# Two graph-attention layers: fewer pairs mixed in f32, a longer lag behind the logits, and reordered start and end

### Which function is being tuned?

```python
def reference(x, adj, W0, b0, W1, a1):            # cut to what matters
    h = maximum(layernorm(x), 0)
    hw = h[None] * W0[:, None]                    # W0: 4 x 128, b0: 4
    e = leaky_relu(einsum('knd,md->knm', hw, h) + b0[:, None, None], 0.2)
    alpha = where(adj == 1, e[0], -9e15)          # 2, 3, 4 take e[1], e[2], e[3]
    x = x + softmax(alpha, -1) @ h
    h = maximum(layernorm(x), 0)
    hW = h @ W1
    s = (hW @ a1[:128])[:, None] + (hW @ a1[128:])[None, :]
    e = where(adj > 0, where(s > 0, s, 0.2 * s), -9e15)
    return x + elu(softmax(e, 1) @ hW)
```

### Which lines change?

Every eighth pair instead of every fourth is mixed in f32 behind the first chunk, LAG is 4 instead of 3, and three of the eight odd conversions of a chunk go from VectorE to ScalarE. h^T is scaled by the root of |w0| where it is kept, so that the other factor of the logits is the same two halves times a sign (one VectorE instruction a chunk in place of one ScalarE and two VectorE ones). The small w0 loads go to the queue behind the first load of x, more turns of the identity go through TensorE at the start, and the last chunk mixes its last four steps block by block and closes, finishes and stores each block of 128 rows by itself.

```diff
...
-LAG = 3
+LAG = 4
 AHEAD = 4
-WHOLE = 4
+WHOLE = 8
+ACT_ODD = (3, 7, 13)
 ROUND = 2
 EARLY_SUMS, KEEP_BASE0 = 13, 14
-WARM_UP = 14
-JOIN_G, HIGH_G, LOW_G = 7, 8, 12
-CLOSE, MAKE_U = 3, 9
-TURN_U, KEEP_U, PROJECT, KEEP_HW = 9, 14, 13, 1
-KEEP_ST, TURN_ST, KEEP_ROWS, STORE_S, SCALE_ROWS = 2, 5, 8, 6, 9
+WARM_UP, KEEP_WARM = 24, 6
+LAST_PAIRS = 4
+FLIP_G = 12
+CLOSE, MAKE_U = 4, 9
+TURN_U, KEEP_U, PROJECT, KEEP_HW = 8, 14, 12, 1
+KEEP_ST, TURN_ST, KEEP_ROWS, STORE_S, SCALE_ROWS = 2, 4, 8, 6, 9
 FILL, TABLE_HIGH, TABLE_LOW = (10, 11), (12, 13), (14, 15)
...
+            return "act" if p % 2 == 0 or p % K in ACT_ODD else "dve"
+
+        def converted_by(name, p):
+            return sum(converter(n) == name for n in range(p + 1))
+
         def wait_converted(eng, p):
-            if p < K:
...
+            sp.dma_start(w0all[:, 0, :], w0[0:1, :].to_broadcast([P, D])).then_inc(w0_landed, 16)
+            sp.dma_start(w0T[:, 0:1], w0[0:1, :].rearrange("k d -> d k"), allow_slow_non_contiguous=True).then_inc(w0_landed, 16)
+            sp.dma_start(bias0[:, :], b0.rearrange("(a k) -> a k", a=1).to_broadcast([P, KINDS])).then_inc(w0_landed, 16)
...
                 load_maskT(g)
+            for j in range(CB):
+                sp.wait_ge(res_made, C + j)
+                sp.dma_start(out[cols((C - 1) * CB + j), :], u[:, j, :]).then_inc(last_stored, 16)
             outside = load_flag(sp)
...
                 nc.tensor.transpose(to[0:2 * CB, CW:CW + P], st[:, slots(c), :].rearrange("p t i -> p (t i)"),
                                     ident[:, :]).then_inc(st_turned, 1)
 
-            def warm_up():
-                for n in range(WARM_UP):
+            def keep_going(turns):
+                for n in range(turns):
                     nc.tensor.transpose(accs[0][:, cols(n % CB)], ident[:, :], ident[:, :])
 
             pe.wait_ge(ident_set, 4)
-            warm_up()
+            keep_going(WARM_UP)
...
 
-            def mix1(c, q):
+            def mix1(c, q, pairs):
                 for j in range(CB):
...
                         mix1_opening(c, q)
                     else:
-                        mix1(c, q)
+                        mix1(c, q, pairs)
                     if c == 1 and q == K - ROUND:
                         sum_oks()
...
                 act.wait_ge(h_turned, g + 1)
-                nc.scalar.activation(hT_hi[:, cols(g, CW)], turned_to(g), ACT.Copy, accum_out=h_part[:, g:g + 1]).then_inc(hT_high, 1)
+                nc.scalar.activation(hT_hi[:, cols(g, CW)], turned_to(g), ACT.Copy, scale=root[:, :], accum_out=h_part[:, g:g + 1]).then_inc(hT_high, 1)
 
             def square():
                 act.wait_ge(hT_high, 1)
-                act.wait_ge(root_ready, 1)
-                nc.scalar.activation(squares, hT_hi[:, 0:CW], ACT.Square, scale=root[:, :]).then_inc(squared, 1)
+                nc.scalar.activation(squares, hT_hi[:, 0:CW], ACT.Square).then_inc(squared, 1)
 
...
-            def make_g(c):
-                if c:
-                    act.wait_ge(hT_joined, c)
-                nc.scalar.activation(gT_hi[c % 2][:, :], h_chunk[:, :] if c else turned_to(0), ACT.Copy, scale=w0n[:, 0:1]).then_inc(g_high, 1)
 
...
                 act.wait_ge(table_full, 2 * c + i + 1)
                 nc.scalar.activation(tables[:, i, slots(c), 0:TC], full[:, i, :, :], ACT.Copy).then_inc(table_hi, 1)
 
-            nc.scalar.dma_start(w0all[:, 0, :], w0[0:1, :].to_broadcast([P, D])).then_inc(w0_landed, 16)
-            nc.scalar.dma_start(w0T[:, 0:1], w0[0:1, :].rearrange("k d -> d k"), allow_slow_non_contiguous=True).then_inc(w0_landed, 16)
-            nc.scalar.dma_start(bias0[:, :], b0.rearrange("(a k) -> a k", a=1).to_broadcast([P, KINDS])).then_inc(w0_landed, 16)
             act.wait_ge(consts_set, 6)
...
                         make_h(p // 2 + 3)
-                if p % 2 == 0 and K <= p + AHEAD < PAIRS:
+                if K <= p + AHEAD < PAIRS and converter(p + AHEAD) == "act":
...
-                if k == HIGH_G and c + 1 < C:
-                    make_g(c + 1)
 
...
             def scale_u(c, j):
-                act.wait_ge(mixed1, CB * ((c + 1) * (K // ROUND) - 1) + j + 1)
+                rounds = (c + 1) * (K // ROUND) - (LAST_PAIRS // ROUND if c == C - 1 else 1)
...
                 dve.wait_ge(hT_high, g + 1)
-                if g == 0:
-                    dve.wait_ge(g_high, 1)
-                nc.vector.tensor_tensor(hT_lo[:, cols(g, CW)], turned_to(g), hT_hi[:, cols(g, CW)], ALU.subtract).then_inc(hT_low, 1)
-
-            def join_h(c):
+                nc.vector.scalar_tensor_tensor(hT_lo[:, cols(g, CW)], turned_to(g), root[:, :], hT_hi[:, cols(g, CW)],
+                                               ALU.mult, ALU.subtract).then_inc(hT_low, 1)
+
+            def flip_g(c):
                 dve.wait_ge(hT_low, c + 1)
-                nc.vector.tensor_tensor(h_chunk[:, :], hT_hi[:, cols(c, CW)], hT_lo[:, cols(c, CW)], ALU.add).then_inc(hT_joined, 1)
-
-            def low_g(c):
-                dve.wait_ge(g_high, c + 1)
-                nc.vector.scalar_tensor_tensor(gT_lo[c % 2][:, :], h_chunk[:, :] if c else turned_to(0), w0n[:, 0:1], gT_hi[c % 2][:, :],
-                                               ALU.mult, ALU.subtract).then_inc(g_low, 1)
+                nc.vector.tensor_scalar(gT[:, c % 2, :, :], hT[:, :, cols(c, CW)], flip[:, :], None, ALU.mult).then_inc(flipped, 1)
 
             def split_h(g):
-                tiles = slice(g * CB, g * CB + (2 if g % 2 else CB))
                 if g == 0:
                     dve.wait_ge(rest_set, 9)
-                link(nc.vector.tensor_copy(hcat[:, tiles, 0:D], hs_temp[:, tiles, 0:D]))
-                nc.vector.tensor_tensor(hcat[:, tiles, TC:TC + D], hs_temp[:, tiles, 0:D], hcat[:, tiles, 0:D],
-                                        ALU.subtract).then_inc(h_split, 1)
+                parts = [(slice(g * CB, g * CB + (2 if g % 2 else CB)), hs_temp[:, g * CB:g * CB + (2 if g % 2 else CB), 0:D])]
+                if g % 4 == 1:
+                    kept = (g // 2) * 2
+                    parts.append((slice(g * CB + 2, (g + 1) * CB), hs_keep[:, kept:kept + 2, 0:D]))
+                for tiles, of in parts:
+                    link(nc.vector.tensor_copy(hcat[:, tiles, 0:D], of))
+                    ins = nc.vector.tensor_tensor(hcat[:, tiles, TC:TC + D], of, hcat[:, tiles, 0:D], ALU.subtract)
+                ins.then_inc(h_split, 1)
 
             def prepare_w0():
...
+            def prepare_scales():
+                dve.wait_ge(w_ready, 2)
                 nc.vector.tensor_scalar(slope0[:, :], scale0[:, 0:1], SLOPE, None, ALU.mult)
                 nc.vector.tensor_scalar(shift[:, 0:1], scale0[:, 0:1], GUESS0, None, ALU.mult)
                 nc.vector.tensor_scalar(shift[:, 4:5], bias0[:, 0:1], TOP0, None, ALU.add)
-                link(nc.vector.tensor_scalar(shift[:, 5:6], bias0[:, 0:1], SLOPE, TOP0, ALU.mult, ALU.add))
-                dve.wait_ge(w_ready, 2)
+                nc.vector.tensor_scalar(shift[:, 5:6], bias0[:, 0:1], SLOPE, TOP0, ALU.mult, ALU.add)
+                link(nc.vector.reciprocal(rw0abs[:, :], w0abs[:, :]))
+                link(nc.vector.tensor_tensor(flip[:, :], w0n[:, 0:1], rw0abs[:, :], ALU.mult))
 
             def prepare_other_w0():
...
                 dve.wait_ge(maxed, p + 1)
-                dve.wait_ge(mixed, CB * (p - SPLIT_RING + 2))
+                dve.wait_ge(mixed, CB * (p - SPLIT_RING + 1))
                 nc.vector.tensor_copy(split[:, 0, p % SPLIT_RING, :], prob[:, p % 2, :]).then_inc(p_high, 1)
...
                         make_thirds()
-                if p % 2 and K <= p + AHEAD < PAIRS:
+                if K <= p + AHEAD < PAIRS and converter(p + AHEAD) == "dve":
...
                         table_low(c - 2, k - TABLE_LOW[0])
-                if k == JOIN_G and c + 1 < C:
-                    join_h(c + 1)
-                if k == LOW_G and c + 1 < C:
-                    low_g(c + 1)
+                if k == FLIP_G and c + 1 < C:
+                    flip_g(c + 1)
 
...
                     dve.wait_ge(p_low, split_before(PAIRS))
...
+                return 4 * (C - 1) - 1 + 4 * j + n
+
+            def close1_last(j):
+                c, t = C - 1, (C - 1) * CB + j
+                xj = xs[:, cols(t)]
+                if j == 0:
+                    dve.wait_ge(res_made, c)
+                    dve.wait_ge(res_stored, 16 * c)
+                add_v(c, j)
+                dve.wait_ge(v_added, CB * c + j + 1)
+                nc.vector.tensor_tensor(num[:, j, :], w_sum[:, j, 0:TC], w_sum[:, j, TC:HT], ALU.add).then_inc(closing1, 1)
+                dve.wait_ge(closing1, closed1_last(j, 1))
+                nc.vector.tensor_tensor(num[:, j, :], num[:, j, :], base[1][:, :], ALU.add).then_inc(closing1, 1)
+                dve.wait_ge(closing1, closed1_last(j, 2))
+                nc.vector.reciprocal(rden[:, j:j + 1], num[:, j, D:TC]).then_inc(closing1, 1)
```

(102 more changed lines are left out.)

### What did one profiled run look like?

How to read it: one execution, slowest core, us unless ns; L and a number is a source line. 1 busy time by engine, 2 the same in 40 slices (tenths; PEclk the granted TensorE clock), 3 DMA queues, 4 the chain that set the end, 5 groups by cost and what they waited for, 6 DMA issues and landing times.

```text
span 703.3 us, 17248 instructions
## 1 busy us (share of the span) xinstructions
PE 676.7 (96%) x7009; PEld 554.9 (79%) x7009; DVE 627.7 (89%) x1051; ACT 570.4 (81%) x743; POOL 53.9 (8%) x72
## 2 busy tenths in 40 slices
PE   4899999999999999999999999989999999999994
PEld 2588877777777777777777777889988888888884
DVE  4789799899999999999999999997999889898883
ACT  3998788888888889889888888887989779687661
POOL 3441001001001001001001001010000000000000
PEclk9999999999999999999999999999999999999998
DMA  8878576867677687776777777826997776786900
GB/s 250 289 237 269 181 223 228 266 198 244 222 242 225 229 261 244 242 234 220 240 240 238 218 241 234 209 62 122 176 197 175 172 175 153 169 195 135 196 16 18
DMA packets 210243, 142.17 MB, mean 202 GB/s; under 512 B 135344, under 2 KB 176880, under 8 KB 210160
## 3 DMA queue, kind: packets, MB, share of 16 engines
q1 hardware_dynamic: 209088, 138.85, 69.3%
q0 software_dynamic: 640, 2.10, 0.9%
q10 hardware_dynamic: 432, 0.07, 0.1%
HBM read 71.77 MB, written 35.68 MB: 153 GB/s over the span
## 4 chain that ended last, share of the span: by engine, by line
PE 68%; DVE 13%; issue 11%; ACT 5%; DMA 1%; POOL 1%; ACTq 0%; POOLq 0%; DVEq 0%
PE accs L687 11%; PE zp L689 11%; PE accs L563 9%; PE zp L538 5%; PE zp L534 5%; PE zp L536 5%; PE zp L535 5%; ACT gentle L807 3%; PE accs L566 3%; PE accs L567 3%; PE accs L569 3%; DVE split L1121 2%; DVE prob L1110 2%; PE accs L662 2%; PE zp L676 2%
## 5 line engine op out<-in xcount | busy, mean ns | idle before, releaser
L806 ACT ACTIVATE steep<-zp,shift,scale 128x1024 f32<-128x1024 f32 x128 | 153.9, 1203 | 61.3 <-PE zp L538 61.2
L689 PE MATMUL zp<-tables,split 128*128 128x258 f16 x784 | 173.0, 272 | 0.0
L687 PE MATMUL accs<-tables,mask 128*128 128x258 f16 x784 | 173.0, 273 | 0.0
L904 ACT ACTIVATE steep<-s_b,st 128x512 bf16<-128x512 f32 x256 | 161.2, 710 | 4.5 <-DVE split L1261 4.0
L807 ACT ACTIVATE gentle<-zp,shift,slope 128x1024 f32<-128x1024 f32 x128 | 153.3, 1198 | 0.0
L538 PEld LDWEIGHTS zp<-far,mask 128*128 128x128 bf16 x1024 | 79.1, 98 | 61.0 <-issue 1.1
L566 PE MATMUL accs<-hcat,split 128*128 128x129 f16 x672 | 119.5, 219 | 3.5 <-DVE split L1121 3.5
L567 PE MATMUL accs<-hcat,split 128*128 128x128 f16 x672 | 119.7, 222 | 0.0
L569 PE MATMUL accs<-hcat,split 128*128 128x129 f16 x672 | 119.3, 218 | 0.0
L1110 DVE TENSOR_TENSOR prob<-steep,gentle 128x1024 f32<-128x1024 f32 x84 | 102.4, 1219 | 14.2 <-ACT gentle L807 13.2
L1260 DVE TENSOR_TENSOR mask<-steep,adj_in 128x1024 bf16<-128x1024 bf16 x128 | 87.8, 686 | 19.7 <-PE zp L689 11.5
(11 more groups left out here) (179 smaller groups left out, 1018.8 us busy)
## 6 DMA issues: line engine op xcount, KB each, us to landing
adj_in<-in_adj_dram SPq DMA_DIRECT2D x64, 1024.0 KB, 6.2
mask_kept<-mask SPq DMA_DIRECT2D x64, 512.0 KB, 3.3
xs<-in_x_dram SPq DMA_DIRECT2D x8, 256.0 KB, 8.0
s_b<-st_kept SPq DMA_DIRECT2D x8, 256.0 KB, 4.1
out_dram<-u POOLq DMA_DIRECT2D x8, 256.0 KB, 4.7
adj_in<-mask_kept SPq DMA_TRANSPOSE x32, 6.4
w0all<-in_L_gnn_W_dram SPq DMA_DIRECT2D x1, 192.0 KB, 5.1
a1b<-in_L_gnn_a_dram SPq DMA_DIRECT2D x1, 128.0 KB, 4.2
```

What stands on the lines that cost most here:

```text
L687: nc.tensor.matmul(U[j][:, 0:HT], over[:, r, blk], tables[:, 0, t, :], start=False, stop=(t == T - 1), skip_group_check=True)
L689: mm = nc.tensor.matmul(V[j][:, 0:HT], under[:, under_slot(c * K + k), blk], tables[:, 1, t, :], start=False, stop=(t == T - 1), skip_grou ...
L806: nc.scalar.activation(steep[:, r, :], zp[r][:, :], ACT.Exp, bias=shift[:, 8:9], scale=scale0[:, 0:1])
L904: ins = nc.scalar.activation(relu[:, n % RELU_RING, i * CW:(i + 1) * CW], s_b[:, c % 2, :], ACT.Relu, bias=st[:, t, 1:2])
```

### How fast was the old version?

| what | value |
|---|---|
| median of 3 runs | 706.57 us |
| profiled execution: its own time, its span | 705.24 us, 703.3 us |
| busy over the span: PE, DVE, ACT, POOL | 676.7 (96%), 627.7 (89%), 570.4 (81%), 53.9 (8%) us |
| busy from 330 to 390 us (60 us, first layer): PE, DVE, ACT | 59.62, 57.48, 52.56 us |
| busy from 680 to 703.3 us (the end): PE, DVE, ACT | 14.41, 9.58, 2.54 us |
| last chunk's first scaled block on ACT starts, last one starts | 691.81, 694.45 us |
| DVE's last instruction (the output rows of 4 blocks, x512 elements) | 699.00, took 0.69 us |

### What did the forecast say?

The prediction took TensorE to bound the first layer, with VectorE close behind. From 706.6 us it took 3.5 for the first layer, 2 for the start and 0.7 for the end: 700.4 us, range 697 to 704.

### Faster or slower?

The edit saved 1.3% of the run time.

The kernel after takes 696.66 us, the median of 4 runs (696.30 to 698.14), against 705.92 (705.25 to 707.09) for the kernel before beside it: a ratio of 0.9869, 95% interval 0.9850 to 0.9888, 9.3 us faster. The forecast was 700.4 us, 697 to 704: the right way, too little, and just outside the range. The profiled span went from 703.3 to 694.5 us.

What follows compares the result with a forecast made beforehand.

Steps and rivals of the forecast that it cites:

- TensorE's saving: First layer: fourteen pairs turned from f32 to f16 mixing save TensorE 0.47 us each, 6.6 us, 0.94 a chunk.
- I give half of the gain back: First layer: two nearly full engines, coupled by buffers two pairs deep, sometimes wait for each other; 3 to 4 us remain.
- The estimate of a chunk: First layer, TensorE before: 16 logits, 12 split and 4 whole mixings, 1.5 us closing make 53.3 us; could become 52.4.
- VectorE's sum: First layer: VectorE's work grows from 51.1 to 52.1 us a chunk, level with TensorE.
- The start, 2 us: Kernel start: earlier factors and a busier TensorE start the first exponentials about 2 us sooner.
- The end, 0.5 to 1 us: Kernel end: VectorE's blockwise closing ends where it did; only the smaller last store helps, 0.5 to 1 us.
- The strongest way to the other side: First layer: VectorE keeps 4% idle while its queue grows; chunk 54.3 us, kernel about 711; slower given chance 0.06.

### Why the forecast had the right direction but too small a gain

The main cause of the measured gain of 9.3 us is that the steady chunk of the first layer, which TensorE bounds, went from 54.17 to 52.70 us; five such chunks give 7.3 us. Two parts make it up. 0.92 us is the matrix time of two pairs mixed as three f16 products (1.38 us) instead of in f32 (1.84 us): with every fourth pair in f32 again and all else as changed, the chunk takes 53.62 us. The other 0.55 us is a wait of TensorE for VectorE's split, once a chunk, that the kernel before had and the kernel after has not. The forecast gave the first layer 3.5 us, where 7.5 were measured: it counted on 3.5 us of the first part, which brought 4.6, and put the second at nothing.

- **TensorE's saving, 14 x 0.47 = 6.6 us,** for the fourteen pairs that are mixed in f16 instead of f32. The size per pair was right. Across the whole kernel it brought 4.6 us: with every fourth pair in f32 again the kernel took 701.28 us against 696.66. The steady chunks give 0.92 us each; the rest is lost at the edges, above all at the change of layers.
- **"I give half of the gain back".** The forecast counted only 3.5 of these 6.6 us, because two engines that full were expected to wait for each other now and then. This is the step that failed, together with the missing term below. From 330 to 390 us VectorE is busy 59.29 us of 60, as full as forecast, and TensorE all 60: it waits nowhere in the steady chunks. A queue that is full need not hold up the next engine, if the next one has work in hand. The lag of four pairs gives it that. With the lag at three again, the chunk takes 53.79 us, 1.09 more, nine waits of TensorE for the split are listed over chunks 2 to 6 where the kernel after has none, and the kernel takes 703.71 us. The forecast named the lag and gave it no size. Two of the 6.6 us were lost after all, but at the edges of the layer and not by two full engines waiting for each other in every chunk.
- **A term that was missing: TensorE's wait before.** The estimate of a chunk, 53.3 us, was 0.9 below the measured 54.17. About 0.54 of it was this wait, which stood in the trace; the rest is mostly closing, which takes TensorE 1.87 us instead of the 1.5 estimated. The wait going is worth 0.55 us in each of five chunks, 2.7 us, more than the 1.1 us of the step above. It did not go by the longer lag: with four whole pairs, all odd conversions on VectorE and lag three the chunk took 53.62 us without a wait, the same as with lag four. What is left is g, the other factor of the logits, which took two passes of VectorE and one of ScalarE before, and a looser wait ahead of VectorE's casts, at which nothing had stood before (0.04 us at most). The traces show the way: ScalarE's pass over g (0.63 us, and 0.22 us of waiting for VectorE's joining ahead of it) made the exponentials of a pair 0.85 us late, VectorE stood still 1.11 us for them, and then reached the split that TensorE needed at 40.52 us into the chunk instead of 39.66, with TensorE ready at 40.04. No run takes away ScalarE's pass or VectorE's joining by itself, so the share of each is read from the traces.
- **VectorE's sum, 52.1 us a chunk.** The total was close, 51.99 us measured, but partly by luck: VectorE was busy 51.65 us of a chunk before, not 51.1, and gained 0.34, not 1.0. The three conversions on ScalarE are what keeps it under TensorE: with them on VectorE again it is busy 59.93 of 60 us, ScalarE waits for it, the chunk takes 53.67 us and the kernel 701.80. With four whole pairs the same conversions are worth nothing (700.91 against 701.28 us, the chunk 53.62 in both). So lag, conversions and turned pairs are one change: without either of the first two the turned pairs make the chunk no shorter than four whole pairs do (53.79 and 53.67 against 53.62).
- **The change of layers.** It was not in the sum. From the first exponentials of chunk 7 to the first comparison of layer 2 it took 55.72 us before and 55.86 after: nothing was gained there. The last chunk does not end with TensorE, which waits 1.4 us for VectorE's split near its end, but with VectorE's last split and table, and from 395 to 451 us VectorE stands still for ScalarE just once, 0.60 us. That VectorE's sum is what ends this stretch is read from the traces: with fuller VectorE (all odd conversions there) it takes 57.73 us, with four whole pairs 55.49.
- **The start, 2 us.** It was 1.34 us. The sum counted on logits at the full pace, but they still come at half of it: 3.56 us of waiting for them before the first exponentials, 3.66 before. Most of what was gained lies ahead of them, where the first logits start at 14.25 us instead of 15.36. TensorE had reached its full clock by 8 us (granted clock 1.00 from 8 to 10), but it was at half again (0.50 from 12 to 17) when the logits came, behind an idle stretch of 2.10 us. In other runs with the same start the first exponentials came at 17.97 to 18.28 us instead of 17.72, so the start brought between 0.8 and 1.3 us.
- **The end, 0.5 to 1 us.** It was 0. VectorE closes the blocks one by one at 2.49 us each, as forecast, but ends 0.75 us later behind the last scaled block than before, not level with it. With the old end put back the kernel takes 696.75 us.
- **The strongest way to the other side,** VectorE keeping its idle 4%, did not come: its waits for ScalarE fell from 13.0 to 4.9 us in chunks 2 to 6. They were slack, not a cost of the queue.

### What carries over to other kernels?

An engine's idle share next to a full neighbour is mostly slack and shrinks when it is given more work; do not carry it over as a cost. Ask instead how many units of work the bounding engine has in hand when the other one is late, and compare the sum of its own instructions with the measured period: what is left over (here 0.54 us a chunk) is a wait that can perhaps be taken away. Follow such a wait back through more than one engine: TensorE waited for VectorE, but VectorE was late because of one pass on ScalarE. Sum the last period by itself, since there the engine that finishes last sets the end, whichever bounds the steady state.

### What did the runs show of the hardware that was not expected?

The single pass over g, 1024 elements a partition of f16 to f16 with one scalar, costs 0.40 us from start to start, against 0.60 for a conversion of 1024 int32 to bf16 and 1.14 for a maximum of two f32 tensors. VectorE's timeline after:

```profile
13.11 0.49 DVE L1026 TENSOR_SCALAR gT<-hT,flip 128x1024 f16<-128x1024 f16 x1
...
13.51 0.69 DVE L1114 TENSOR_SCALAR mask<-adj_in 128x1024 bf16<-128x1024 int32 x1
14.11 0.69 DVE L1069 TENSOR_REDUCE most<-zp 128x1 f32<-128x512 f32 x1
```

The Trainium skill, "VectorE: DVE Perf Modes", section "What auto-detection actually checks", has an instruction of one source run in the fastest mode where all its tensors are 16-bit with steps of one and source and destination lie in SBUF with outer dimensions both even or equal, as they are here. The trace agrees in that this is the cheapest pass of its size here; by start to start it costs about a third of the 1.14 us of the f32 maximum.

Ten more turns of the identity at the start brought TensorE to its full clock early, and that was lost again before the first logits. TensorE was busy from 2.19 to 7.36 us, and the turns, 0.21 us apart until then, were 0.15 apart at 6.94. Then it stood idle for 2.10 us and was busy again, with gaps, from 9.46 to 12.4. The granted clock is 1.00 (2.4 GHz) from 8 to 10 us and 0.50 (1.2 GHz) from 12 to 17; it is 1.00 again from 18 to 20 and 0.50 once more from 26 to 27; ahead of that TensorE stood idle for 1.95 us, up to 24.55. The kernel after, columns as above:

```profile
8.00:10.00 2.00, 0.48 (x2) 0.28 (x2) 1.82 (x14) 1.09 (x3) 1.05 (x6) 1.00 1.05 393
12.00:14.00 2.00, 0.98 (x3) 0.10 (x1) 1.72 (x4) 2.00 (x5) 0.80 (x4) 0.50 1.06 375
...
18.00:20.00 2.00, 0.47 (x3) 0.22 (x3) 1.57 (x10) 2.00 (x3) 1.57 (x3) 1.00 0.91 234
26.00:27.00 1.00, 1.00 (x6) 0.51 (x5) 1.00 (x4) 0.61 (x2) 0.00 (x0) 0.50 1.07 397
```

So the products of 512 columns from 14.25 us on start 0.43 us apart, twice the 0.22 of later ones, and turn at 17.2 us. Before, they turned between 18.6 and 20.7 us. TensorE of the kernel after:

```profile
14.65 0.63 PE L550 MATMUL zp<-gT,hT 128*128 128x512 f16 x1
...
15.08 0.63 PE L551 MATMUL zp<-gT,hT 128*128 128x512 f16 x1
...
19.60 0.38 PE L549 MATMUL zp<-gT,hT 128*128 128x512 f16 x1 [1.53 <-issue]
...
19.81 0.38 PE L550 MATMUL zp<-gT,hT 128*128 128x512 f16 x1
```

The Trainium skill, "TensorE: Matmul & The Clock Gate", section "Wait — 56ns, not 53.3ns?", gives 426.7 and 215.7 ns for a matmul of 512 columns at 1.2 and at 2.4 GHz, and these rows agree.
